# A graph layer on one core: lookups by edge tile, copies by quadrant, earlier row loads, three pairs in parts and a shared last store

### What does this kernel compute?

```python
# x: (50000, 64) f32; src, dst: (25000,) int32, sorted by dst; edge_attr_64: (25000, 64) f32
in_agg  = segment_sum(edge_attr_64, dst, num_segments=50000)
out_agg = segment_sum(edge_attr_64, src, num_segments=50000)
h = relu(concatenate([in_agg, out_agg, x], axis=1) @ W1 + b1)     # W1: (192, 256)
y = x + h @ W2 + b2                                               # W2: (256, 64)
out = (y - mean(y)) / sqrt(var(y) + 1e-5)                         # over the 64 features of a node
```

### What was edited?

The lookup of one edge tile is one product of 128 rows and 12 columns instead of four of 32 rows and 3 columns. A bank then holds all 12 columns for each row, and ScalarE copies each bank in four pieces of 32 partitions, each with the columns of its own quadrant: 20 copies instead of 5. ScalarE's weighed one-hots stand around these copies by a table of how many are made ahead of each bank. The starts of the windows of rows by destination are made between VectorE's slot one-hots instead of behind them, so that the SyncE queue can start on those loads there. Pairs 0, 1 and 2 have their parts by destination, and then by source and macro, taken one after the other on VectorE, TensorE and ScalarE. For the last pair ScalarE scales and stores three of the eight node columns, and VectorE scales the other five, which SyncE stores. The diff, cut to its core:

```diff
+LAST_BY_ACT = 3
...
 PARTS_BY_ACT = 3
 BEFORE = 14
 BETWEEN = 9
-AHEAD = 16
+AHEAD = (92, 92, 108, 119, 119)
 ORDER = [4, 5, 6, 3, 0, 1, 2]
 
 BLANK = 14
...
             return not isinstance(m, int) or m >= n
 
+        def from_last(m):
+            return isinstance(m, int) and m == LAST
+
+        last_out = out[LAST * PAIR:N_PAD, :].rearrange("(p n) d -> p n d", p=P)
+
         def in_turn(engine, first, end, step):
 
             lo, hi = max(-(-first // SIX), 1), end // SIX
...
             in_turn(sp, 2, LAST, steady)
             load_cols(LAST // SIX, LAST % SIX)
             load_x(LAST // SIX, LAST % SIX)
+            sp.wait_ge(last_finished, 1)
+            sp.dma_start(last_out[:, LAST_BY_ACT:8], y_t[LAST % SIX % 2][:, LAST_BY_ACT:8]).then_inc(last_stored, 16)
 
             def general_path():
                 sp.wait_ge(all_stored, 1)
...
                     nc.gpsimd.indirect_dma_start(
                         out=rows_t[m % 3][:, 0, t, :], out_offset=None, in_=rows_tiled[:, :],
                         in_offset=bass.IndirectOffsetOnAxis(ap=slot_row[:, slot_column(m, t):slot_column(m, t) + 1], axis=0),
-                        bounds_check=E_PAD, oob_is_err=False).then_inc(out_rows_in[m % 3] if m > 1 else out_first[m][t // THIRDS], 16)
+                        bounds_check=E_PAD, oob_is_err=False).then_inc(out_rows_in[m % 3] if m > 2 else out_first[m][t // THIRDS], 16)
 
             def general_path():
                 pool.wait_ge(all_stored, 1)
...
                 for half in range(2):
                     at = c * 2 + half
                     hots(chunk(by_slot, at, CHUNK), chunk(slot[:], at, CHUNK), P, 1).then_inc(by_slot_made, 1)
+                if n == 2:
+
+                    dve.wait_ge(starts_turned, 1)
+                    nc.vector.tensor_copy(first_edge[0:1, 0:BINS].rearrange("o (k c) -> o c k", c=THIRDS), start_row.rearrange("o (c k) -> o c k", c=THIRDS)).then_inc(verdict_chain, 1)
+                    dve.wait_ge(verdict_chain, 2)
+                    nc.vector.tensor_scalar(window_start[:], first_edge[0:1, 0:BINS], float(E_PAD - P), 1.0, ALU.min, ALU.add).then_inc(windows_ready, 1)
                 if 1 <= n and n + 1 < HOT_CHUNKS and ORDER[n + 1] >= PARTS_BY_ACT:
                     parts_of(ORDER[n + 1])
 
-            dve.wait_ge(starts_turned, 1)
-            nc.vector.tensor_copy(first_edge[0:1, 0:BINS].rearrange("o (k c) -> o c k", c=THIRDS), start_row.rearrange("o (c k) -> o c k", c=THIRDS)).then_inc(verdict_chain, 1)
-            dve.wait_ge(verdict_chain, 2)
-            nc.vector.tensor_scalar(window_start[:], first_edge[0:1, 0:BINS], float(E_PAD - P), 1.0, ALU.min, ALU.add).then_inc(windows_ready, 1)
             nc.vector.tensor_tensor(sizes[:], first_edge[0:1, 1:BINS + 1], first_edge[0:1, 0:BINS], ALU.subtract).then_inc(verdict_chain, 1)
             nc.vector.tensor_tensor(fall[:], ends[:, 0, :], ends[:, 1, :], ALU.subtract).then_inc(ends_chain, 1)
             dve.wait_ge(upto_made, THIRDS)
...
             def pair_hots(k, i):
                 m, b, u = k * SIX + i, i % 2, k * 2 + i // 3 + 1
                 dve.wait_ge(in_rows_in[i % 3], u * (TILES * 16))
-                dve.wait_ge(out_rows_in[i % 3], (u if i % 3 == 2 else u - 1) * (TILES * 16))
+                dve.wait_ge(out_rows_in[i % 3], (u - 1) * (TILES * 16))
                 if from_pair(m, 2):
                     dve.wait_ge(agg_ready, m - 1)
                 nc.vector.tensor_tensor(local[b][:], rows_t[i % 3][:, :, :, D].bitcast(I32), base[b][:].unsqueeze(1).to_broadcast([P, 2, TILES]), ALU.subtract).then_inc(local_ready, 1)
...
             def first_hots():
 
+                taken = [2 * n for n in range(1, 7)]
+
                 def some(m, side, tiles):
                     at = (slice(None), slice(side, side + 1), tiles)
-                    one = nc.vector.tensor_tensor(local[m][at], rows_t[m][:, side:side + 1, tiles, D].bitcast(I32), base[m][:, tiles].unsqueeze(1), ALU.subtract)
-                    two = nc.vector.tensor_tensor(rest[m][at], rows_t[m][:, side:side + 1, tiles, 0:D], upper(rows_t[m][:, side:side + 1, tiles], D), ALU.subtract)
+                    one = nc.vector.tensor_tensor(local[m % 2][at], rows_t[m][:, side:side + 1, tiles, D].bitcast(I32), base[m % 2][:, tiles].unsqueeze(1), ALU.subtract)
+                    two = nc.vector.tensor_tensor(rest[m % 2][at], rows_t[m][:, side:side + 1, tiles, 0:D], upper(rows_t[m][:, side:side + 1, tiles], D), ALU.subtract)
                     return at, one, two
 
                 def one_hots(m, side, tiles):
                     for t in range(tiles.start, tiles.stop):
-                        made = nc.vector.tensor_scalar(hot[m][:, side, t, :], node_order[:].rearrange("p n i -> p (n i)"), local[m][:, side, t:t + 1], None, ALU.is_equal)
+                        made = nc.vector.tensor_scalar(hot[m % 2][:, side, t, :], node_order[:].rearrange("p n i -> p (n i)"), local[m % 2][:, side, t:t + 1], None, ALU.is_equal)
                     return made
 
                 def last_of(m, at):
-                    return nc.vector.tensor_tensor(last_part[m][at], rest[m][at], upper(rest[m][at], D), ALU.subtract)
-
-                for m in range(2):
+                    return nc.vector.tensor_tensor(last_part[m % 2][at], rest[m % 2][at], upper(rest[m % 2][at], D), ALU.subtract)
+
+                def in_side(m):
                     dve.wait_ge(in_rows_in[m], TILES * 16)
+                    if m == 2:
+                        dve.wait_ge(agg_ready, 1)
+                        dve.wait_ge(local_ready, 2)
                     at, one, two = some(m, 1, slice(0, TILES))
                     one.then_inc(first_chain, 1)
                     two.then_inc(first_chain, 1)
-                    dve.wait_ge(first_chain, m * 2 + 2)
+                    dve.wait_ge(first_chain, taken.pop(0))
                     one_hots(m, 1, slice(0, TILES))
                     last_of(m, at).then_inc(first_in_hots, 1)
-                for m in range(2):
+
+                def out_macro_0(m):
                     dve.wait_ge(out_first[m][0], THIRDS * 16)
                     at, one, two = some(m, 0, slice(0, THIRDS))
                     one.then_inc(first_chain, 1)
                     two.then_inc(first_chain, 1)
-                    dve.wait_ge(first_chain, m * 2 + 6)
+                    dve.wait_ge(first_chain, taken.pop(0))
                     one_hots(m, 0, slice(0, THIRDS))
                     last_of(m, at).then_inc(first_out_hots, 1)
+
+                def out_macro_1(m):
                     dve.wait_ge(out_first[m][1], THIRDS * 16)
                     at, one, two = some(m, 0, slice(THIRDS, TILES))
                     one.then_inc(local_ready, 1)
...
                     one_hots(m, 0, slice(THIRDS, TILES)).then_inc(hots_ready, 1)
                     dve.wait_ge(rest_ready, m + 1)
                     last_of(m, at).then_inc(parts_ready, 1)
-                    nc.vector.tensor_scalar(base[m][:], base[m][:], float(2 * PAIR), None, ALU.add).then_inc(local_ready, 1)
-                    if m == 0:
-                        add_bias(0, 0)
+                    nc.vector.tensor_scalar(base[m % 2][:], base[m % 2][:], float(2 * PAIR), None, ALU.add).then_inc(local_ready, 1)
+
+                in_side(0)
+                in_side(1)
+                out_macro_0(0)
+                out_macro_1(0)
+                add_bias(0, 0)
+                in_side(2)
+                out_macro_0(1)
+                out_macro_1(1)
+                turn(0, 0)
+                norm(0, 0)
+                add_bias(0, 1)
+                scales(0, 0)
+                out_macro_0(2)
+                out_macro_1(2)
 
             def add_bias(k, i):
                 b = i % 2
...
                 scales(k, i)
 
             first_hots()
-            in_turn(dve, 0, LAST - 1, steady)
+            in_turn(dve, 1, LAST - 1, steady)
             for m in range(LAST - 1, PAIRS):
                 at = (m // SIX, m % SIX)
                 turn(*at)
...
                 if m < LAST:
                     add_bias(*behind_it(*at))
                 scales(*at)
+            b = LAST % SIX % 2
+            dve.wait_ge(stored[b], 16 * (LAST // 2))
+            for n in range(LAST_BY_ACT, 8):
+                last = nc.vector.tensor_scalar(y_t[b][:, n, :], res[b][:, n, :], mean[b][:, n:n + 1], rstd[b][:, n:n + 1], ALU.subtract, ALU.mult)
+            last.then_inc(last_finished, 1)
 
             def general_path():
                 dve.wait_ge(all_stored, 1)
...
                 nc.scalar.copy(counts[:, :, lo:hi], rank_banks[n][0:MACROS, 0:(hi - lo) * CODES].rearrange("p (t c) -> p c t", c=CODES)).then_inc(counts_kept, 1)
                 by_tiles(done, done + BETWEEN)
                 done += BETWEEN
-            by_tiles(done, TILES_BY_ACT * HOT_TILES)
             act.wait_ge(counted, len(BANKS))
-            by_parts(0, AHEAD)
+
+            def products(lo, hi):
+
```

(105 more changed lines are left out.)

### Where does the old version spend its time?

The page is one execution under the profiler, slowest core; times in us unless marked ns, Lnnn a source line. Parts: engine busy times, 40 slices in busy tenths (PEclk is TensorE's granted clock), DMA queues, the critical chain, the costliest instruction groups (busy, mean ns, idle before and its releaser), DMA issues.

```text
span 536.3 us, 20854 instructions
## 1 busy us (share of the span) xinstructions
PE 477.6 (89%) x7670; PEld 272.6 (51%) x7670; DVE 473.6 (88%) x1764; ACT 356.2 (66%) x847; POOL 334.0 (62%) x315
## 2 busy tenths in 40 slices
PE   3932497599999989999999999999999999999992
PEld 3922495254545444555555554555545455554550
DVE  7997395459999989999999999999999999999992
ACT  3996490227676757676676767676676767677675
POOL 3000003777777877777777777777777777777600
PEclk9999998789999999999999999999999999999997
DMA  4992002325565555555556565555555556555621
GB/s 110 248 236 64 4 2 46 71 48 135 137 151 125 117 149 142 131 145 125 144 130 144 126 156 132 140 139 133 140 134 153 126 143 149 126 144 130 164 72 40
DMA packets 75947, 66.37 MB, mean 124 GB/s; under 512 B 50840, under 2 KB 51864, under 8 KB 75384
## 3 DMA queue, kind: packets, MB, share of 16 engines
q1 hardware_dynamic: 59440, 43.17, 33.2%
q0 software_dynamic: 9408, 9.80, 11.2%
q10 hardware_dynamic: 7056, 12.85, 6.2%
HBM read 52.78 MB, written 13.00 MB: 123 GB/s over the span
## 4 chain that ended last, share of the span: by engine, by line
PE 62%; DVE 12%; issue 12%; POOL 10%; DMA 2%; ACT 1%; POOLq 0%; SPq 0%; DVEq 0%
PE ps_hid L1081 22%; PE ps_hid L1077 13%; PE ps_y L1131 11%; PE ps_agg L1061 10%; POOL rows_t L497 10%; DVE room_a L557 2%; PE ps_y L1040 2%; PE ps_y L1041 2%; DVE mates L708 2%; DMA rows_t<-rows_tiled_dram,slot_row 1%; PE ps_hid L1017 1%; DVE upto L609 1%; DVE stats L779 1%; DVE mates L601 1%; DVE mates L704 1%
## 5 line engine op out<-in xcount | busy, mean ns | idle before, releaser
L497 POOL DMA_INDIRECT rows_t<-rows_tiled_dram,slot_row x294 | 329.6, 1121 | 171.6 <-issue 89.1
L1081 PE MATMUL ps_hid<-room_d,w 64*128 64x512 f32 x784 | 178.6, 594 | 1.4 <-ACT room_d L953 0.7
L934 ACT ACTIVATE room_d<-room_d,shift,rstd 128x64 f32<-128x64 f32 x392 | 135.3, 433 | 1.0 <-DVE shift L795 0.9
L915 ACT ACTIVATE room_c<-ps_hid,b 128x1024 f32<-128x1024 f32 x98 | 105.4, 1114 | 40.8 <-ACT room_d L934 26.0
L1081 PEld LDWEIGHTS ps_hid<-room_d,w 64*128 64x128 f32 x784 | 76.2, 188 | 93.9 <-issue 91.9
L708 DVE TENSOR_SCALAR mates<-node_order,local 128x176 bf16<-128x176 bf16 x564 | 109.2, 296 | 0.0
L1077 PE MATMUL ps_hid<-x_T,w 64*128 64x512 f32 x392 | 97.4, 615 | 0.0
L1131 PE MATMUL ps_y<-room_c,w 128*32 128x256 f32 x1568 | 94.7, 382 | 0.2 <-ACT room_c L915 0.2
L1061 PE MATMUL ps_agg<-mates,rows_t 128*32 128x168 bf16 (+1 forms) x1176 | 70.8, 244 | 11.7 <-DVE mates L728 8.6
L1061 PE MATMUL ps_agg<-mates 128*32 128x168 bf16 (+1 forms) x2352 | 75.1, 243 | 0.0
L926 ACT ACTIVATE std<-var_d,eps 128x8 f32<-128x8 f32 x49 | 14.7, 301 | 88.9 <-DVE var_d L788 88.9
(11 more groups left out here) (131 smaller groups left out, 394.8 us busy)
## 6 DMA issues: line engine op xcount, KB each, us to landing
x_T<-x_cols_dram SPq DMA_DIRECT2D x49, 256.0 KB
x_t<-x_dram SPq DMA_DIRECT2D x49, 256.0 KB
out_dram<-room_d ACTq DMA_DIRECT2D x49, 256.0 KB
rows_t<-rows_dram SPq DMA_DIRECT2D x294, 32.5 KB
room_b<-macro_flat SPq DMA_DIRECT2D x4, 1200.5 KB
rows_t<-rows_tiled_dram,slot_row POOLq DMA_INDIRECT x294, 2.8
mates<-mate_flat SPq DMA_DIRECT2D x4, 392.0 KB, 6.4
w<-w_dram SPq DMA_DIRECT2D x2, 192.0 KB, 26.1
```

The lines of the kernel that those rows point to most:

```text
L497: nc.gpsimd.indirect_dma_start(out=rows_t[m % 3][:, 0, t, :], out_offset=None, in_=rows_tiled[:, :], in_offset=bass.IndirectOffsetOnAxis(a ...
L915: nc.scalar.activation(hid[:, c, :], ps_hid[c][:].rearrange("p a n -> p (a n)"), ACT.Relu, bias=b_1[:, c:c + 1]).then_inc(relu_done, 1)
L934: last = nc.scalar.activation(y_t[b][:, n, :], res[b][:, n, :], ACT.Identity, bias=shift[b][:, n:n + 1], scale=rstd[b][:, n:n + 1])
L1081: mm = nc.tensor.matmul(ps_hid[c][:, a, :], w_1[feats, part, c * P:(c + 1) * P], agg[feats, part, :], start=False, stop=part == 1, skip_gr ...
```

### How fast was the old version?

| What | us |
| --- | --- |
| Median of three runs | 541.31 |
| The profiled execution's own time / its span | 538.09 / 536.3 |
| First lookup on TensorE; last copy of the lookups on ScalarE ends | 34.78; 61.59 |
| First product over the slots; last one starts | 64.21; 84.76 |
| `slot_row` made by VectorE; first indirect load on GpSimd | 86.51; 87.46 |
| Layer 1 of pair 1 starts on TensorE | 111.77 |
| Layer 1 of the last pair, its last products start | 520.26 |
| Last scaling ends; span ends | 532.97; 536.3 |
| Busy in the span: TensorE, VectorE, ScalarE, GpSimd | 89%, 88%, 66%, 62% |

### What was expected?

The prediction took the lookups, through TensorE's waits for instructions, to bound the start, and GpSimd's loads to pace the pairs. It summed 541.3 - 10.2 - 0.5 - 1.6 = 529.0 us, range 523 to 533 us.

### Did it help?

New time over old: 0.972, so faster.

The changed kernel took 525.93 us (median of four runs, 524.83 to 526.26), the kernel before 541.38 us beside it (four runs, 537.53 to 543.24). The ratio is 0.972, with a 95% interval of 0.9665 to 0.9775. The forecast was 529.0 us, with a range of 523 to 533 us.

A forecast was written before the change was run, and what follows sets the result against it.

The forecast's parts named there:

- TensorE waits for instructions in the lookups: Lookups: about 118 products take 1.2 us, then TensorE waits 2.25 us for instructions, once 7.39 us; 196 products end that.
- Slot rows come 10.2 us earlier: Start of the pairs: `slot_row` and GpSimd's first indirect load come 10.2 us earlier, `slot_row` near 76.4 us.
- Behind that a plain shift: After GpSimd's first indirect load: all that follows was expected to move earlier with the 10.2 us of the slot rows.
- Pairs in parts give 0 to 1 us: Pairs 0 to 2: layer 1 of pair 2 some 3 us earlier, but GpSimd's loads leave probably 0 to 1 us.
- The tail gives 1.6 us: Last pair: eight scalings, 2.76 us, become about 1.1 us, three on ScalarE beside five on VectorE; 1.6 us less.
- The sum from 541.3 us: Whole kernel: 541.3 - 10.2 (slot rows) - 0.5 (pairs in parts) - 1.6 (tail) = 529.0 us.

### Why was the prediction right, and what it mis-sized?

The main cause is the lookups. With them alone changed (one product per edge tile in place of four, ScalarE's copies by quadrant, its one-hots in a new order), the kernel took 527.6 us where the kernel before took 537.48 us beside it, 9.9 us less; the whole change took 525.93 us. With four products per tile put back into the changed kernel, and nothing else, it took 538.05 us.

- **"TensorE waits for instructions in the lookups": right.** The old lookups were 784 products and as many weight loads. In every kernel with that count they come in groups of 128 loads (256 instructions with their products) in about 1.1 us with 2.3 to 2.9 us of nothing between them, and one longer stop near 36 us. In each of the six stops of the kernel before, the DMA queue for instructions brings one block of 16 KB, and TensorE goes on 1.3 to 1.5 us after it has landed. At 392 products (two of 64 rows per tile) the first stop alone is left, ScalarE waits 4.89 us at it, and the kernel takes 533.42 us. At 196 products there is no such stop in the lookups. The gain is not in the arithmetic: 42 loads of 128 columns in 1.20 us are 29 ns each, and 136 narrow ones in 1.20 us are 9 ns each, 35 ns for the four that did the same work.
- **"Slot rows come 10.2 us earlier": mis-sized.** It was 9.1 us in the traces (first indirect load at 78.35 us, before 87.46 us). ScalarE's last copy was to end at 51.4 us and ended at 52.3 us. The step that was mis-sized is the 20 copies at an estimated 0.25 us, 5.0 us in all: they took 6.6 us, 0.34 us each for 16 of them and 0.28 us for four. The prediction's own terms, 63 one-hots at 0.27 us and 20 copies at 0.25 us from 28.4 us on, add up to 50.4 us and not to the 51.4 us it states, so the 1.0 us too many hid most of the miss; that was luck. The last 70 products on TensorE, put at 3.5 us, took 1.9 us, which bound nothing.
- **"Behind that a plain shift": right as to the mechanism.** A kernel with the short lookups whose copies were made 8.85 us late by other work of ScalarE lost 7.15 us. What comes before the first indirect load is paid for nearly one to one. The traces show why: from the first of its 294 indirect loads to the last, GpSimd sat idle about 0.3 us between any two and nowhere longer, in all eight profiled executions.
- **"Pairs in parts give 0 to 1 us": right, and nearer to 0.** Alone they took 538.5 us against 537.48 us, with an interval of 0.9989 to 1.0078. Layer 1 of pair 2 started 3.2 us earlier, and TensorE's waits for the one-hots of later pairs rose from 2.7 to 5.5 us: their rows come at GpSimd's pace.
- **"The tail gives 1.6 us": right.** 1.56 us in the trace, 1.9 us in the medians of the tail alone.
- **The sum from 541.3 us: missed by 3.1 us.** The time lies inside the forecast range of 523 to 533 us. The sum was 541.3 - 10.2 (earlier slot rows) - 0.5 (pairs in parts) - 1.6 (tail) = 529.0 us. The terms as measured in the traces, 9.1 and 1.6 us, make 10.7 us; the medians of the first comparison differ by 15.4 us. In the two traces a further 1.5 us lies between the first indirect load and the last pair's scales, 442.55 us before and 441.02 us after. That the forecast gain, 12.3 us, is so near the 12.2 us between the two spans is luck: 1.1 us too much for the slot rows stood against 1.0 us too little for the stretch behind them. The other 3 us of the medians lie in the spread of the kernel before, which is not one time: its profiled execution took 538.09 us, its medians were 541.38, 537.48 and 539.3 us in three series, and single runs lay between 533.79 and 543.24 us. The sum took the median of three runs as the point to subtract from, and against the medians of 25 and 13 runs the change is worth about 11.6 and 13.4 us.

That spread was small only in the kernels with the short stream of lookups, whenever their pairs start. Kernels with 784 products (the kernel before, the tail alone, the pairs alone, and the changed kernel with four products) spread over 5.2 to 8.7 us in ten runs or more; with 392 products over 5.3 us in ten; the three with 196 products stayed within 1.1 to 1.5 us, the one with late copies too, though in four runs each (four runs of the kernel before spread over 5.7 us). The one with late copies was 6.2 us faster than the kernel before with a first indirect load only 0.9 us earlier. So the change seems to have removed two things, the late start and some 2 to 4 us that came and went in the pairs behind it. How the length of the lookups reaches so far stays open, and the single trace of the kernel with the tail alone, 784 products too, shows none of the loss. What the profiled executions show of it is in the last section.

### What carries over to other kernels?

Where TensorE's line shows short bursts with equal counts of loads and equal gaps that nothing in the profile ends, count instructions, not columns: fewer and wider products, even with outputs that are thrown away and extra copies to pick the right ones, are the remedy. The DMA queue for instructions, seen in one gap, confirms it or not. Such a stop hides the next limit: here ScalarE's one-hots and copies took over after 9.3 us. Restarting a pipeline with more of a lead is worth nothing if a later stage (GpSimd's loads here) runs at its own pace, and a forecast should take its starting point from as many runs of the kernel before as there are.

### What was not expected of the hardware?

A copy of 32 partitions by 126 columns took ScalarE 334 ns on average where one of 128 partitions by 126 columns took 338 ns: four pieces cost at least four times one. Two of the wide copies back to back took 0.51 us together, while the narrow ones followed each other every 0.34 us. By page ScalarE: Activation LUTs of the Trainium skill, section What ACT_TABLE_LOAD costs, an ACTIVATE with immediate scale and bias takes 186 ns and 0.833 ns per element of the row on a tile of 128 partitions, which for 126 columns makes an estimate of 291 ns. The wide copies are 47 ns above that estimate and the narrow ones 43 ns.

GpSimd's indirect loads take 1.00 us as a rule and up to 1.7 us at times, and in what follows the start of the pairs that is a difference between the kernels. Between the first load of pair 6 and that of pair 15 there are 15, 14 and 15 loads over 1.3 us in the profiled executions of the kernel before, of the changed kernel with four products and of the kernel with the pairs alone; there are 9 or 10 in the other five. From the first load to the last pair's scales the first three took 442.55, 445.05 and 442.6 us, the other five 439.7 to 441.0 us. In the kernel before, nine of those 15 start inside VectorE's last split of the rows (L711), five inside its first split (L704) and one inside the addition of the bias. In the five kernels with 9 or 10, no load of that stretch that starts in the first split is long; in the other three, four or five are. The timeline of VectorE, then of GpSimd:

```profile
124.35 0.94 DVE L711 TENSOR_TENSOR mates<-mates 128x768 bf16<-128x768 f32 x1
132.77 0.94 DVE L711 TENSOR_TENSOR mates<-mates 128x768 bf16<-128x768 f32 x1
138.56 0.95 DVE L704 TENSOR_TENSOR mates<-rows_t 128x768 f32<-128x768 f32 x1
156.13 0.95 DVE L704 TENSOR_TENSOR mates<-rows_t 128x768 f32<-128x768 f32 x1
...
124.68 1.50 POOL L497 DMA_INDIRECT rows_t<-rows_tiled_dram,slot_row  x1 [0.30 <-issue]
126.48 1.10 POOL L497 DMA_INDIRECT rows_t<-rows_tiled_dram,slot_row  x1 [0.30 <-issue]
...
133.10 1.50 POOL L497 DMA_INDIRECT rows_t<-rows_tiled_dram,slot_row  x1 [0.30 <-issue]
138.93 1.44 POOL L497 DMA_INDIRECT rows_t<-rows_tiled_dram,slot_row  x1 [0.30 <-issue]
156.26 1.69 POOL L497 DMA_INDIRECT rows_t<-rows_tiled_dram,slot_row  x1 [0.30 <-issue]
```

Both VectorE operations read two operands from SBUF, and the long loads start inside them. The load at 156.26 us starts 0.82 us before its operation ends and takes 1.69 us; the one at 138.93 us starts 0.58 us before the end and takes 1.44 us. That holds for nearly all: a load that starts inside such an operation of VectorE takes 1.00 us and what is left of the operation, less 0.12 us, and one that starts anywhere else, inside the one-hots (one operand) too, takes 1.00 us. Of the 2256 loads from pair 2 on in the eight traces, 2250 agree with this to within 0.04 us. Page SBUF — State Buffer of the Trainium skill, section Who interferes with whom, has such an instruction of VectorE contend with a GpSimd instruction that reads SBUF; these rows agree with that.

It also shows where the pairs lose time. A pair takes TensorE 8.57 us, and six loads with their pauses of 0.3 us take 7.8 us and what they are lengthened by: 8.87 and 9.11 us for pairs 6 and 8 before, 8.41 and 7.91 us after. All 294 loads were lengthened over 1.00 us each by 36.1 us in total before, by 33.0 us after and by 40.9 us with four products put back. The chain that ended last runs over GpSimd's loads, or the one-hots that wait for them, until 223 us before and until 213 us after, in the execution of 540.63 us with four products put back up to the last pair, and in the kernels with the lookups alone, the tail alone or the late copies only until 117 to 134 us. Whether that also spreads the runs of one kernel is not shown, as one execution of each was traced, and no experiment moved VectorE's operations to try it.

With the pairs in parts TensorE's granted clock from 94 to 103 us, where pair 0 ends, was 0.97 after, and 0.62 from 103 to 112 us, the stretch that answers to it before, a mean of time at 2.4 GHz and at 1.2 GHz; the 32 products of pair 0's layer 2 took 1.90 us after and 2.94 us before. Before, TensorE had stood idle for 4.53 us until 106.31 us, ahead of the sums that come just before that layer 2. With the pairs in parts alone the kernel took 538.5 us against 537.48 us, so none of this shows in the time.
